# A DLRM tower on one core: the ids of the later lookup sets are spread during the second set's lookups instead of the first's

## The chip, the cores and the metric

The kernel runs on one NeuronCore of a Trainium2 chip. The metric is the device time of one execution in microseconds, lower is better. Engines are called PE (TensorE), DVE (VectorE), ACT (ScalarE), POOL (GpSimd) and SP (the queue that only issues transfers here).

## What is computed

For 512 samples, 39 embedding rows of 32 numbers are fetched from 39 tables, each by its own id. For each of the 741 pairs (i, j) of the 39 rows a bilinear form with its own 32x32 matrix gives one number; these 741 numbers and 16 dense inputs pass through three dense layers.

```
e = stack([tbl_f[ids[:, f]] for f in range(39)], axis=1)       # 512 x 39 x 32
z = einsum('bpc,apc,bpa->bp', e[:, ROW], w, e[:, COL])         # 741 pairs
h = concatenate([z, dense_ctx], axis=1)                        # 757
h = maximum(h @ W_top1 + b_top1, 0)                            # 512
h = maximum(h @ W_top2 + b_top2, 0)                            # 256
y = h @ W_top3
```

## The kernel before

The 39 fields are sorted by table size and put into ten blocks of four fields (the last has three). A block's 4x32 numbers fill the 128 partitions, the batch of 512 lies along the free axis. Blocks 0, 1, 3 and 4 ("look" blocks, sets 0 to 3, 16 fields with tables of 1000 or 1250 rows) are looked up on PE; the other six ("gather" blocks) are fetched row by row with 92 indirect transfers that POOL issues one after the other (line 374), 16 for a full block, and are then turned on PE (`turn`, line 621).

**A lookup set.** The tables of a set lie in SBUF as 125 partitions with 8 (sets 0 and 1) or 10 (sets 2 and 3) chunks. Ahead of its lookups a set needs three things:

- its ids on all 128 partitions. `spread_ids(s, h)` (line 593) does half a set with two matmuls: the stationary operand has 16 rows and 128 equal columns that are one only in the wanted field's row, the moving operand is the 16x512 array of ids in fp16. ACT copies the two results into `half_ids_sb` (`halve_ids`, line 418). There are eight half sets, `("ids", s, h)`.
- its tables split into three bf16 parts; DVE makes the second and third (`take_rests`, line 484, and `take_lows`, line 489).
- a one-hot array for each chunk, made by DVE (`make_one_hots`, line 499) from `half_ids_sb` and a mark per partition. Four buffers exist. DVE makes three ahead, and the lookup in place i of the list has DVE make one-hot i+3, which waits until lookup i-1 has used the buffer. The first one-hot of a set waits for both halves of the set's ids.

`look(s, c)` (line 605) is then 12 matmuls, three parts by four fields, four of which run side by side in the array (128x32 tiles). After the last chunk ACT copies the block to `e_sb` (line 443).

**The pairs.** `contract` (line 642) multiplies up to two units of pair tiles with `w_sb` into a ring of three double PSUM buffers, `u_ps`; DVE multiplies each with the other factor (`multiply`, line 511), and `add_up` (line 658) sums over partitions on PE into `z_ps`. `fill` (line 675) does parts of the first dense layer, whose results POOL adds (line 384). `place_dense` (line 549) puts the dense inputs into their rows.

**The order** of the work of PE, ACT and DVE is one list, `STEPS`, that `plan_steps` writes out by hand: each engine goes through it and takes its own part of each step. The beginning of the list is what the change rewrites. A half set of ids takes a slot of the same PSUM ring as the units, and waits until the entry three places earlier in the list `ENTRIES` has been read (`wait_for_slot`).

**The start on PE.** PE first runs `warm_up(8)`: eight 128x128x512 matmuls on a zeroed array (line 581), results not used. Then come the three half sets (0,0), (0,1), (1,0), then, inside the branch for the first lookup, `warm_up(4)`, then the lookups. The remaining five half sets stand one each after lookups 2 to 6 of set 0.

**The start on SP.** The queue issues the small ids (`short_ids`, 32 KB), the ids of the gathered fields (`ids`, 46 KB), on which all gathers wait, then `spreading` (64 KB: 16 partitions with 16x128 fp16 numbers each, the stationary operands of `spread_ids`), then the weights.

Of the kernel before, what the change touches and what calls it, by code (L numbers as in the profile page):

```python
# [6 lines left out]
BATCH = 512  # L7
# [5 lines left out]
LANES = 128  # L13
# [12 lines left out]
LOOK_BLOCKS = [n for n, kind in enumerate(KINDS) if kind == "look"]  # L26
GATHER_BLOCKS = [n for n, kind in enumerate(KINDS) if kind == "gather"]
LOOKED_UP = QUAD * len(LOOK_BLOCKS)
TABLE_PARTS = 125
SET_ROWS = [1000, 1000, 1250, 1250]  # L30
SET_CHUNKS = [rows // TABLE_PARTS for rows in SET_ROWS]
# [52 lines left out]
RING = 3  # L84
# [32 lines left out]
def plan_steps():  # L117
    steps = []
    looked = [0] * len(LOOK_BLOCKS)
    summed = [0]  # L120
    filled = [0]
    turned = [GATHER_BLOCKS[0]]

    def look(s, count):
        for _ in range(count):
            steps.append(("look", s, looked[s]))
            looked[s] += 1
            if looked[s] == SET_CHUNKS[s]:
                steps.append(("keep", LOOK_BLOCKS[s]))

    def spread(*halves):
        for h in halves:
            steps.append(("ids", h // 2, h % 2))

    def contract(n, k):
        if k < len(GROUPS[n]):
            steps.append(("group", GROUPS[n][k]))

    def add_up(last):
        while 2 * summed[0] + 1 <= last - 3:  # L140
            steps.append(("sum", summed[0]))
            summed[0] += 1

    def group(n, k):
        contract(n, k)
        add_up(GROUPS[n][min(k, len(GROUPS[n]) - 1)][-1])

    def fill(last, count):
        for _ in range(count):
            c = FILLS[filled[0]][2] if filled[0] < len(FILLS) else Z_CHUNKS  # L150
            if c < Z_CHUNKS - 1 and 2 * Z_LAST_ROUND[c] + 1 <= last - 3 - FILL_LAG:
                steps.append(FILLS[filled[0]])
                filled[0] += 1

    spread(0, 1, 2)
    look(0, 2)
    spread(3)
    for h in range(4, 2 * len(LOOK_BLOCKS)):
        look(0, 1)
        spread(h)  # L160
    look(0, SET_CHUNKS[0] - looked[0])
    steps.append(("dense",))
    group(0, 0)
    look(1, 8)
    group(1, 0)
    look(2, 1)
    steps.append(("turn", turned[0]))
    group(1, 1)
    look(2, 1)
    for k in range(3):  # L170
        group(2, k)
        look(2, (3, 3, 2)[k])
    for k in range(4):
        if k:
            look(3, 2)
        group(3, k)
        look(3, 1)
    for n in range(LOOK_BLOCKS[-1], BLOCKS):
        pairs = [units for units in GROUPS[n] if len(units) == 2]
        for k, units in enumerate(pairs):  # L180
            steps.append(("group", units))
            last = units[-1]
            if k == len(pairs) - 1 and len(GROUPS[n]) > len(pairs):
                last += 1
                steps.append(("group", [last]))
            add_up(last)
            if k >= len(pairs) - 1 - TURN_LEAD and turned[0] < n + 1 < BLOCKS and filled[0] % HALVES == 0:
                turned[0] = n + 1
                steps.append(("turn", n + 1))
                continue  # L190
            ahead = sum(len(g) == 2 for g in GROUPS[LAST_BLOCK]) - 1 - k if n == LAST_BLOCK else LANES
            fill(last, 2 if len(FILLS) - filled[0] > ahead + 1 and n == LAST_BLOCK else 1)
    while summed[0] < ROUNDS:
        steps.append(("sum", summed[0]))
        summed[0] += 1
    steps.extend(FILLS[filled[0]:])
    return steps
# [6 lines left out]
ENTRIES, SPARE_USES = [], []  # L204
# [26 lines left out]
def build(nc, tables, order, dense_t, ids, short_ids, set_tables, row_marks, w_slabs, w1, b1, w2, b2, w3,  # L231
# [3 lines left out]
    f16 = mybir.dt.float16  # L235
# [4 lines left out]
    with ExitStack() as stack:  # L240
# [6 lines left out]
        def sem(name):  # L247
# [32 lines left out]
        z_flat = z_sb[:].rearrange("p c b -> p (c b)")  # L280
        short_ids_sb = z_flat[0:LOOKED_UP, BATCH:2 * BATCH].bitcast(i32)
        narrow_ids_sb = z_flat[0:LOOKED_UP, 2 * BATCH:2 * BATCH + BATCH // 2].bitcast(f16)
        spreading_sb = z_flat[0:LOOKED_UP, 3 * BATCH:3 * BATCH + LOOKED_UP * LANES // 2].bitcast(f16).rearrange(
            "p (i m) -> p i m", m=LANES)
        warming_sb = rows_flat[:, (len(GATHER_BLOCKS) - 1) * BATCH:len(GATHER_BLOCKS) * BATCH].bitcast(bf16)

        u_ps = psum("u_ps", [LANES, RING, 2, BATCH])
# [32 lines left out]
        spreading_loaded = sem("spreading_loaded")  # L320
# [3 lines left out]
        warmed = sem("warmed")  # L324
# [12 lines left out]
        ids_halved = sem("ids_halved")  # L337
# [48 lines left out]
        @block.sync  # L386
        def _(sp):
            def load_w(n):
                first, end = SLAB_OF_BLOCK[n], SLAB_OF_BLOCK[n + 1]
                sp.dma_start(w_sb[:, first:end, :], w_slabs[:, first:end, :]).then_inc(w_loaded[n], 16)  # L390

            sp.dma_start(short_ids_sb, short_ids).then_inc(short_ids_loaded, 16)
            sp.dma_start(ids_sb[:], ids).then_inc(ids_loaded, 16)
            sp.dma_start(spreading_sb, spreading).then_inc(spreading_loaded, 16)
            load_w(0)
            load_w(1)
            sp.dma_start(dense_sb[:], dense_t).then_inc(dense_loaded, 16)
            sp.dma_start(placing_sb[:], placing).then_inc(dense_loaded, 16)
            sp.dma_start(identity_sb[:], identity).then_inc(identity_loaded, 16)
            sp.dma_start(summing_sb[:], summing).then_inc(summing_loaded, 16)  # L400
            for n in range(2, 6):
                load_w(n)
            sp.dma_start(w1_sb[:], w1).then_inc(w1_loaded, 16)
            for n in range(6, BLOCKS):
                load_w(n)
            sp.dma_start(b1_sb[:], b1).then_inc(tail_loaded, 16)
            sp.dma_start(w2_sb[:], w2.rearrange("(m p) n -> p m n", p=LANES)).then_inc(tail_loaded, 16)
            sp.dma_start(w3_sb[:], w3).then_inc(tail_loaded, 16)
            sp.dma_start(b2_sb[:], b2).then_inc(tail_loaded, 16)
            sp.wait_ge(y_kept, 1)  # L410
            sp.dma_start(out, y_sb[0:LANES:DIM, :]).then_inc(stored, 16)
            sp.wait_ge(stored, 16)
# [130 lines left out]
        def _(pe):  # L543
# [9 lines left out]
            def wait_for_slot(p):  # L553
                if p < RING:
                    return
                kind, k = ENTRIES[p - RING][:2]
                if kind == "unit":
                    pe.wait_ge(multiplied, k + 1)
                elif kind == "ids":
                    pe.wait_ge(ids_halved, p - RING + 1)  # L560
                else:
                    pe.wait_ge(blocks_kept, k + 1)

# [15 lines left out]
            def warm_up(count):  # L579
                for _ in range(count):  # L580
                    last = nc.tensor.matmul(spare_ps[:], warming_sb[:, 0:LANES], warming_sb[:, LANES:LANES + BATCH],  # L581
                                            start=True, stop=True)
                return last

            def spread_ids(s, h):
                p = ENTRY["ids", s, h]
                wait_for_slot(p)
                if p == 0:
                    pe.wait_ge(spreading_loaded, 16)
                    pe.wait_ge(ids_narrowed, 1)  # L590
                for half in range(2):
                    item = QUAD * s + 2 * h + half
                    last = nc.tensor.matmul(u_ps[:, p % RING, half, :], spreading_sb[:, item, :], narrow_ids_sb,  # L593
                                            start=True, stop=True)
                last.then_inc(ids_spread, 1)

# [81 lines left out]
                    last.then_inc(partials_made, 1)  # L678

            pe.wait_ge(warming_cleared, 1)  # L680
            warm_up(8)
            for step in STEPS:
                if step == ("look", 0, 0):
                    warm_up(4).then_inc(warmed, 1)
                if step[0] == "ids":
                    spread_ids(step[1], step[2])
                elif step[0] == "dense":
                    place_dense(DENSE_CHUNKS[0])
                elif step[0] == "look":
                    look(*step[1:])  # L690
                elif step[0] == "turn":
                    turn(step[1])
                elif step[0] == "group":
                    contract(step[1])
                elif step[0] == "sum":
                    add_up(step[1])
                elif step[0] == "fill":
                    fill(step)
# [7 lines left out]
            for m in range(M1):  # L706
                pe.wait_ge(hidden1_kept, m + 1)
                for n in range(M2):
                    last = nc.tensor.matmul(hidden2_ps[n], w2_sb[:, m, LANES * n:LANES * (n + 1)],  # L709
                                            hidden1_sb[:, m, :], start=m == 0, stop=m == M1 - 1)  # L710
# [96 lines left out]
```

## Time and profile before

| | us |
|---|---|
| median of 3 runs | 193.38 |
| lowest, highest of them | 188.65, 196.78 |
| the profiled execution, its own time | 189.86 |
| its span, first to last instruction | 188.1 |
| PE busy in the span | 176.4 (94%) |
| DVE busy | 150.3 (80%) |
| POOL busy | 112.9 (60%) |
| ACT busy | 36.8 (20%) |

All rows come from the profiled execution. Its own time is 1.76 us more than the span. The times of the runs lie 8 us apart. Busy shares are averages over a start in which tables and ids are brought in, a stretch of lookups, and a long stretch of pair work; a row of one stretch says more about a change there than the average. Matmuls overlap their neighbours, so a matmul's own duration is longer than its distance to the next; distances between starts are used for costs.

### The profile page before, as it was taken

The numbers are of one execution on the slowest core, as the hardware profiler recorded it, in microseconds if no ns is written. First come the engines' busy times: TensorE is split into PE (matmuls) and PEld (weight loads), VectorE is DVE, ScalarE is ACT, GpSimd is POOL, SyncE is SP. The second block draws the span as 40 slices with busy tenths as digits, with TensorE's granted clock in tenths as the row PEclk, the third lists the DMA queues.
The fourth block names the chain that finished last, engine by engine and source line by source line (L and its number), as shares of the span: only waits on it lengthen the run. The fifth ranks groups of instructions, "written<-read, shape, count | busy, mean of one in ns | idle before, by whom it ended". The sixth has DMA issues, their size and how long they took to land.

```text
span 188.1 us, 3814 instructions
## 1 busy us (share of the span) xinstructions
PE 176.4 (94%) x1620; PEld 56.6 (30%) x1620; DVE 150.3 (80%) x146; ACT 36.8 (20%) x55; POOL 112.9 (60%) x112
## 2 busy tenths in 40 slices
PE   6899995996899899999999999999999999999994
PEld 2222332341243222332223232233223223234440
DVE  3587799999999689798999889999998866775500
ACT  2518302000100120120212021112115121122503
POOL 0678777878878777777777777789320232535200
PEclk9999999999999999999999999999999999999999
DMA  6999940100000010110000100110000000000000
GB/s 192 368 354 402 394 133 10 14 14 13 13 16 14 11 17 13 15 14 14 14 14 14 17 14 11 17 14 0 2 3 0 3 0 0 3 0 0 5 0 0
DMA packets 6793, 10.13 MB, mean 54 GB/s; under 512 B 2676, under 2 KB 5192, under 8 KB 6648
## 3 DMA queue, kind: packets, MB, share of 16 engines
q1 hardware_dynamic: 3112, 6.00, 8.9%
q0 software_dynamic: 2944, 1.51, 5.1%
q10 hardware_dynamic: 720, 2.37, 3.6%
q8 instruction: 13, 0.21, 0.5%
q14 instruction: 4, 0.03, 0.1%
HBM read 9.88 MB, written 0.00 MB: 53 GB/s over the span
## 4 chain that ended last, share of the span: by engine, by line
PE 81%; DVE 12%; DMA 2%; issue 2%; ACT 1%; SPq 0%; DVEq 0%
PE u_ps L642 28%; PE z_ps L658 23%; PE spare_ps L675 9%; PE spare_ps L605 8%; DVE product_sb L511 6%; DVE one_hot_sb L499 5%; PE u_ps L709 4%; PE u_ps L593 3%; DMA z_sb<-in_spreading 2%; PE u_ps L703 2%; PE spare_ps L621 2%; DVE rest_sb L484 1%; PE z_ps L549 1%; PE spare_ps L581 1%; ACT e_sb L443 1%
## 5 line engine op out<-in xcount | busy, mean ns | idle before, releaser
L511 DVE TENSOR_TENSOR product_sb<-u_ps,e_sb 128x1024 f32<-128x1024 f32 x95 | 111.7, 1218 | 16.7 <-PE u_ps L642 16.4
L374 POOL DMA_INDIRECT rows_sb<-in_tbl,ids_sb x92 | 92.4, 1004 | 32.7 <-issue 27.7
L642 PE MATMUL u_ps<-e_sb,w_sb 32*128 32x512 f32 (+2 forms) x368 | 59.9, 638 | 3.7 <-ACT e_sb L443 2.4
L658 PE MATMUL z_ps<-product_sb,summing_sb 128*32 128x512 f32 x380 | 50.3, 603 | 0.0
L499 DVE TENSOR_SCALAR one_hot_sb<-half_ids_sb,row_marks_sb 128x2048 bf16<-128x2048 f16 x36 | 25.6, 756 | 4.1 <-ACT half_ids_sb L418 2.1
L642 PEld LDWEIGHTS u_ps<-e_sb,w_sb 32*128 32x128 f32 (+2 forms) x368 | 17.1, 183 | 27.7 <-DVE product_sb L511 17.9
L675 PE MATMUL spare_ps<-z_sb,w_sb 128*32 128x256 f32 x320 | 23.7, 379 | 0.0
L384 POOL TENSOR_TENSOR partial_sb<-rest_sb,partial_sb 128x512 f32<-128x512 f32 x6 | 7.7, 1276 | 20.8 <-ACT rest_sb L432 20.8
L658 PEld LDWEIGHTS z_ps<-product_sb,summing_sb 128*32 128x32 f32 x380 | 8.0, 108 | 35.3 <-DVE product_sb L511 22.0
L384 POOL TENSOR_TENSOR partial_sb<-table_sb,partial_sb 128x512 f32<-128x512 f32 x10 | 12.6, 1276 | 9.2 <-ACT table_sb L432 9.1
L605 PE MATMUL spare_ps<-one_hot_sb,table_sb 128*32 128x512 bf16 x144 | 14.8, 397 | 2.8 <-DVE one_hot_sb L499 2.7
L675 PEld LDWEIGHTS spare_ps<-z_sb,w_sb 128*32 128x32 f32 x320 | 10.5, 110 | 20.5 <-issue 19.1
L605 PE MATMUL spare_ps<-one_hot_sb,rest_sb 128*32 128x512 bf16 x144 | 14.7, 393 | 0.0
L605 PE MATMUL spare_ps<-one_hot_sb,low_sb 128*32 128x512 bf16 x144 | 14.7, 393 | 0.0
L432 ACT ACTIVATE table_sb<-spare_ps 128x512 f32<-128x512 f32 x10 | 6.0, 596 | 28.5 <-PE spare_ps L675 28.5
L418 ACT ACTIVATE half_ids_sb<-u_ps 128x1024 f16<-128x1024 f32 x8 | 8.0, 1024 | 9.3 <-PE u_ps L593 9.3
L443 ACT ACTIVATE e_sb<-spare_ps 128x512 f32<-128x512 f32 x4 | 2.4, 597 | 37.1 <-PE spare_ps L605 37.1
L605 PEld LDWEIGHTS spare_ps<-one_hot_sb,table_sb 128*32 128x32 bf16 x144 | 4.1, 97 | 15.0 <-DVE one_hot_sb L499 6.4
L451 ACT ACTIVATE z_sb<-z_ps 128x512 f32<-128x512 f32 x6 | 3.6, 597 | 21.0 <-PE z_ps L658 21.0
L709 PE MATMUL u_ps<-rows_sb,w_sb 128*128 128x512 f32 x16 | 7.1, 597 | 0.0
L432 ACT ACTIVATE rest_sb<-spare_ps 128x512 f32<-128x512 f32 x6 | 3.6, 597 | 17.2 <-PE spare_ps L675 17.2
L581 PE MATMUL spare_ps<-rows_sb 128*128 128x512 bf16 x12 | 5.5, 629 | 1.5 <-DVE rows_sb L514 1.5
(36 smaller groups left out, 72.0 us busy)
## 6 DMA issues: line engine op xcount, KB each, us to landing
w_sb<-in_w SPq DMA_DIRECT2D x1, 1536.0 KB, 11.6
rows_sb<-in_tbl,ids_sb POOLq DMA_INDIRECT x92, 2.4
table_sb<-in_set ACTq DMA_DIRECT2D x2, 640.0 KB, 7.3
table_sb<-in_set ACTq DMA_DIRECT2D x2, 512.0 KB, 4.3
w_sb<-in_w_slabs SPq DMA_DIRECT2D x1, 640.0 KB, 16.5
w_sb<-in_w_slabs SPq DMA_DIRECT2D x1, 576.0 KB, 15.2
w_sb<-in_w_slabs SPq DMA_DIRECT2D x1, 512.0 KB, 14.3
w_sb<-in_w SPq DMA_DIRECT2D x1, 512.0 KB
```

The source lines that it names most:

```text
L374: pool.indirect_dma_start(rows_sb[:, g, t, q, :], None, tables[k], bass.IndirectOffsetOnAxis(ap=ids_sb[:, t, k:k + 1], axis=0),).then_inc( ...
L384: pool.tensor_tensor(partial_sb[:, m, :], stage(k), partial_sb[:, m, :], ALU.add).then_inc(parts_added, 1)
L418: act.activation(half_ids_sb[:, s, 2 * BATCH * h:2 * BATCH * (h + 1)], u_ps[:, ENTRY["ids", s, h] % RING].rearrange("p t b -> p (t b)"), A ...
L432: act.activation(stage(k), spare_ps[:], ACT.Copy).then_inc(parts_staged, 1)
L499: dve.tensor_scalar(one_hot_sb[:, i % HOT_SLOTS], half_ids_sb[:, s, :], row_marks_sb[:, mark:mark + 1], None, ALU.is_equal).then_inc(one_h ...
L511: dve.tensor_tensor(product_sb[:, k % PRODUCT_SLOTS], u_ps[:, ENTRY["unit", k] % RING], factor, ALU.mult).then_inc(multiplied, 1)
L581: last = nc.tensor.matmul(spare_ps[:], warming_sb[:, 0:LANES], warming_sb[:, LANES:LANES + BATCH], start=True, stop=True)
L605: last = nc.tensor.matmul(spare_ps[DIM * q:DIM * (q + 1), :], table_of(s, part)[:, q, c, :], one_hot_sb[:, i % HOT_SLOTS, BATCH * q:BATCH ...
L642: last = nc.tensor.matmul(u_ps[:, ENTRY["unit", k] % RING, half, :], w_sb[row:row + rows, slab, :], moving, start=True, stop=True, tile_po ...
L658: last = nc.tensor.matmul(z_ps[DIM * group:DIM * (group + 1), :], summing_sb[:, DIM - row:2 * DIM - row], product_sb[:, (t // 2) % PRODUCT ...
L675: last = nc.tensor.matmul(spare_ps[rows, batch], w1_sb[:, c, columns], z_sb[:, c, batch], start=half == 0, stop=half == HALVES - 1, tile_p ...
L709: last = nc.tensor.matmul(hidden2_ps[n], w2_sb[:, m, LANES * n:LANES * (n + 1)], hidden1_sb[:, m, :], start=m == 0, stop=m == M1 - 1)
```

## The change

The beginning of `STEPS` is rewritten. The half sets (0,0), (0,1), (1,0) stay first; the four matmuls on zeros become a step of their own behind them; the half set (1,1) follows these, so that it now stands ahead of the first lookup. Then all eight lookups of set 0 run with nothing in between. The other four half sets, (2,0) to (3,1), stand after the first four lookups of set 1. The first warm-up has seven matmuls instead of eight. The stationary operand of `spread_ids` is now one column of a 16x16 identity, read with step zero as 128 columns, so `spreading` shrinks from 64 KB to 16 rows of 32 bytes; SP issues it ahead of `ids`. `wait_for_slot` counts the half sets by their own number, since they no longer stand in the first places of the ring.

```diff
     spread(0, 1, 2)
-    look(0, 2)
+    steps.append(("warm", 4))
     spread(3)
-    for h in range(4, 2 * len(LOOK_BLOCKS)):
-        look(0, 1)
-        spread(h)
-    look(0, SET_CHUNKS[0] - looked[0])
+    look(0, 8)
     steps.append(("dense",))
     group(0, 0)
-    look(1, 8)
+    for h in range(4, 2 * len(LOOK_BLOCKS)):
+        look(1, 1)
+        spread(h)
+    look(1, SET_CHUNKS[1] - looked[1])
     group(1, 0)
...
-        spreading_sb = z_flat[0:LOOKED_UP, 3 * BATCH:3 * BATCH + LOOKED_UP * LANES // 2].bitcast(f16).rearrange(
-            "p (i m) -> p i m", m=LANES)
+        spreading_sb = z_flat[0:LOOKED_UP, 3 * BATCH:3 * BATCH + LOOKED_UP // 2].bitcast(f16)
...
             sp.dma_start(short_ids_sb, short_ids).then_inc(short_ids_loaded, 16)
+            sp.dma_start(spreading_sb, spreading).then_inc(spreading_loaded, 16)
             sp.dma_start(ids_sb[:], ids).then_inc(ids_loaded, 16)
-            sp.dma_start(spreading_sb, spreading).then_inc(spreading_loaded, 16)
...
-                kind, k = ENTRIES[p - RING][:2]
+                kind, k, *half = ENTRIES[p - RING]
...
-                    pe.wait_ge(ids_halved, p - RING + 1)
+                    pe.wait_ge(ids_halved, 2 * k + half[0] + 1)
...
-                    last = nc.tensor.matmul(u_ps[:, p % RING, half, :], spreading_sb[:, item, :], narrow_ids_sb,
+                    last = nc.tensor.matmul(u_ps[:, p % RING, half, :], spreading_sb[:, item:item + 1].broadcast_to([LOOKED_UP, LANES]), narrow_ids_sb,
...
-            warm_up(8)
+            warm_up(7)
             for step in STEPS:
-                if step == ("look", 0, 0):
-                    warm_up(4).then_inc(warmed, 1)
-                if step[0] == "ids":
+                if step[0] == "warm":
+                    warm_up(step[1]).then_inc(warmed, 1)
+                elif step[0] == "ids":
...
-        "spreading": np.repeat(np.eye(LOOKED_UP, dtype=np.float16)[:, :, None], LANES, axis=2),
+        "spreading": np.eye(LOOKED_UP, dtype=np.float16),
```

## Rows read from the trace of the kernel before

**Rows 1.** Busy time by stretch: stretch, length, then each engine's busy time.
```profile
24.00:47.00 23.00, 18.62 (x232) 6.32 (x220) 22.93 (x26) 1.19 (x2) 17.82 (x18) 1.00 0.15 31
47.00:188.00 141.00, 136.19 (x1232) 43.99 (x1232) 111.90 (x103) 25.75 (x43) 80.24 (x78) 1.00 0.05 9
```
**Rows 2.** The chain that ended last, in order of time: start us, us, what.
```profile
1.66 4.20 DMA z_sb<-in_spreading
...
5.91 2.74 PE u_ps L593 x6
8.64 1.82 PE spare_ps L581 x4
...
16.04 0.53 PE u_ps L593 x2
16.57 0.76 PE spare_ps L605 x12
...
20.57 0.99 PE z_ps L549 x8
21.56 1.08 PE u_ps L642 x4
...
22.67 1.22 DVE product_sb L511
23.89 3.32 DVE one_hot_sb L499 x5
...
32.12 2.27 DVE product_sb L511 x2
...
47.08 1.52 PE spare_ps L605 x24
```
**Rows 3.** PE's matmuls in order of time: start us, us, what, idle before.
```profile
1.46 3.59 PE L581 MATMUL spare_ps<-rows_sb 128*128 128x512 bf16 x8 [1.46 <-DVE rows_sb L514]
...
10.57 0.62 PE L605 MATMUL spare_ps<-one_hot_sb,table_sb 128*32 128x512 bf16 x4
...
12.65 0.66 PE L605 MATMUL spare_ps<-one_hot_sb,low_sb 128*32 128x512 bf16 x4
...
13.91 0.40 PE L605 MATMUL spare_ps<-one_hot_sb,table_sb 128*32 128x512 bf16 x4
...
27.71 0.39 PE L605 MATMUL spare_ps<-one_hot_sb,low_sb 128*32 128x512 bf16 x4
28.89 1.14 PE L642 MATMUL u_ps<-e_sb,w_sb 32*128 32x512 f32 x8 [0.80 <-ACT e_sb L443]
...
31.71 0.66 PE L621 MATMUL u_ps<-identity_sb,rows_sb 128*128 128x128 f32 x4
```
**Rows 4.** DVE's instructions in order of time, during set 0's lookups.
```profile
9.02 2.74 DVE L499 TENSOR_SCALAR one_hot_sb<-half_ids_sb,row_marks_sb 128x2048 bf16<-128x2048 f16 x4 [2.10 <-ACT half_ids_sb L418]
...
16.80 1.20 DVE L484 TENSOR_TENSOR rest_sb<-table_sb 128x1024 f32<-128x1024 f32 x1
...
19.18 2.17 DVE L499 TENSOR_SCALAR one_hot_sb<-half_ids_sb,row_marks_sb 128x2048 bf16<-128x2048 f16 x3
```
**Rows 5.** ACT's instructions in order of time: the first three half sets.
```profile
6.97 2.85 ACT L418 ACTIVATE half_ids_sb<-u_ps 128x1024 f16<-128x1024 f32 x3 [4.05 <-PE u_ps L593]
```
**Rows 6.** SP's issues in order of time.
```profile
1.21 0.41 SPq L393 DMA_DIRECT2D ids_sb<-in_ids  x1
```
**Rows 7.** Transfers: what, count, size, median us from issue to landing.
```profile
rows_sb<-in_tbl,ids_sb POOLq DMA_INDIRECT x92, 2.4
...
z_sb<-in_short_ids SPq DMA_DIRECT2D x1, 32.0 KB, 2.7
...
row_marks_sb<-in_row_marks ACTq DMA_DIRECT2D x1, 9.0 KB, 3.6
```
**Rows 8.** POOL's gathers in order of time: the first and the sixteenth.
```profile
5.45 1.19 POOL L374 DMA_INDIRECT rows_sb<-in_tbl,ids_sb  x1 [5.00 <-DMA ids_sb<-in_ids]
...
25.67 1.02 POOL L374 DMA_INDIRECT rows_sb<-in_tbl,ids_sb  x1 [0.30 <-issue]
```

## The prediction

> **What bounds the kernel now.** I read the stretches first, then the chain of waits, then each engine in time over the first 33 us. After 47 us PE is busy 136 of 141 us, so that part is PE's own work, and whatever happens ahead of it only shifts it [rows 1]. From 24 to 47 us DVE is busy 22.93 of 23 us. The chain says the same: it leaves PE at 22.67, where DVE multiplies unit 0, and comes back to PE at 47.08 [rows 2]. So the question is when DVE can begin its unbroken run at 22.67; each microsecond won there should arrive at the end, if nothing in set 1's part takes it back.
>
> What sets 22.67 is a PE chain: spreading lands at 5.86, six spreading matmuls, four matmuls on zeros, eight lookups with five half sets between them, the dense inputs and unit 0 [rows 2, 3]. DVE waits meanwhile: 2.10 us for the first ids [rows 4], 1.3 us ahead of 22.67 (19.18 + 2.17 = 21.35), and smaller waits between one-hots.
>
> **PE's clock in this stretch.** Eight matmuls on zeros take 3.59 us, 0.45 us each, the 1.2 GHz level. The four side by side of a lookup start 0.42 us apart up to 12.65 (10.57 to 12.65 are five such steps), a lookup 1.27 us; from 13.91 on the quartets start 0.22 us apart, a lookup 0.65 us, the 2.4 GHz level [rows 3]. So the level rose near 13.4. Before it PE had worked from 5.91 with no more than 0.1 us idle: 2.7 us of 16-row matmuls, 1.9 us on zeros, then 2.7 us of lookups. The first two did not bring the rise by the time the lookups began.
>
> **The change, part by part.**
>
> *The transfer of spreading.* It is issued at 1.21 instead of 1.66 [rows 6, 2] and is small. Its landing is not shown: the 32 KB of ids landed 2.7 us after issue, the 9 KB of marks in short rows 3.6 us, the old transfer 4.2 us [rows 7, 2]. That gives 3.9, 4.8 or 5.4. Marks are nearest in kind (short rows), short ids in place on the queue; I take the middle of these two, 4.4. The Trainium skill (DMA: Bandwidth & Descriptors, Specifications) says that pieces under 512 B cost a read-modify-write; by that the 32-byte rows gain nothing per row and the landing would be at the marks' 4.8, 0.2 us later than my sum.
>
> *Seven matmuls on zeros for eight.* They end at 1.46 + 7 x 0.45 = 4.6 instead of 5.05. So spreading starts at 4.6 (5.4 at worst), not 5.91. ACT's first three copies follow at one per 0.95 us [rows 5]: 1.06 us after the start, so two are ready at 7.6 and DVE's first one-hot starts there instead of 9.02. Its table work ended at 6.92, the waits of rows 4 start there; this is no bound.
>
> *Half set (1,1) ahead of the lookups.* Two more matmuls at the low level, 0.9 us. PE: 4.6 + 2.7 + 1.9 + 0.9 = 10.1 minus overlaps of about 0.1, so the first lookup starts at 10.0 instead of 10.57. One-hot 0 is ready at 8.3, so only PE counts. The slot that it needs was read by ACT by 6.6.
>
> *Set 0's lookups without spreading.* At the high level a half set cost 0.53 us and lengthened the lookup beside it from 0.65 to 0.76 [rows 2]. Five of them leave: 3.2 us. If the clock rises at 13.4 as before, 2.7 lookups are done by then and 5.3 x 0.65 = 3.5 us remain, so set 0 ends at 16.9 instead of 20.5. But then DVE is the nearer bound: one-hot 7 waits for lookup 3, done at 14.4, and for one-hot 6 before it, so it ends at 15.2; table parts of set 1, 2.4 us (16.80 to 19.18 [rows 4]), end at 17.6; three one-hots, 2.1 us, end at 19.7. Unit 0 is ready at 16.9 + 0.99 + 1.08, say 19.1 with its waits [rows 2]. So DVE begins at 19.7 instead of 22.67: **3.0 us**.
>
> *Four half sets among set 1's lookups.* They cost PE 4 x 0.64 = 2.6 us, in a stretch where it had slack: set 1 ended at 28.1 and its first units, made from 28.89, waited for DVE until 32.12 [rows 2, 3]. Set 1 now starts at 19.1, goes at 1.29 us a pair for four pairs (24.3), four lookups more to 26.9, ACT's copy, units from 27.9 and ready from 28.5. DVE's run from unit 0 to unit 1 took 32.12 - 22.67 = 9.45 us, so it comes to 29.2. One new wait: one-hot 15 needs the fourth lookup's buffer, used at 23.9, where DVE is there at 19.7 + 1.22 + 4 x 0.66 = 23.6. That gives **0.3 us** back. The halves of set 2 are copied by 22.6, DVE wants them at 27.4; covered. Without DVE's own work as cover the four would cost their 2.6 us.
>
> *ids behind spreading on SP.* One issue later, 0.45 us. POOL's first gather moves from 5.45 to 5.9, and the sixteenth lands at 25.67 + 2.4 + 0.45 = 28.5 [rows 7, 8]; its turn now comes at about 29.7 (31.71 before [rows 3]), a margin of 1.2 us. Later turns have several us. Taken as nothing. If gathers came later than that, their lateness minus 1.2 would be lost.
>
> **The sum.** 3.0 - 0.3 = 2.7 us against the profiled execution: 189.86 - 2.7 = 187.2. That execution is 3.5 us below the median of 193.38, and its lookups were lucky in one thing that the change touches. In the old order lookups alternate with 16-row matmuls from 13.25 on. Had the level not risen in the short run of lookups before, it could have stayed low: 8 x 1.27 + 5 x 0.9 = 14.7 us from 10.57 puts set 0's end at 25.2 instead of 20.5, or 194.6 in all. The runs lie between 188.65 and 196.78, and no other place of this trace has so much at stake. In the new order eight lookups stand in one run, so the level should rise within it. If it comes halfway, near 16.8, set 0 ends at 18.6, unit 0 is ready at 20.7, and the gain against the profiled execution is 1.9: 188.0. I forecast the median at **187.9**.
>
> The Trainium skill (TensorE: Matmul & The Clock Gate, The HAM clock gate) says the point of the rise is variable from run to run, because the chip's watching does not start with the kernel. One trace can't show this; by that rule the old runs would scatter between 189 and 195 and the new ones between 187 and 188.3, and without it both would stand 2.7 apart.
>
> **Rivals.**
> - *The scatter has another cause.* For it: no row shows a second level history. All runs move by 2.7: 193.38 - 2.7 = 190.7, which is -1.4%. Chance 0.20.
> - *The gain does not reach the end.* Spreading lands at 5.4, one-hot 15 and the gathers are late, set 1's end becomes PE-bound. The slack there is only 29.2 - 28.5 = 0.7 us, which speaks for it; the rows' prices speak against. Gain 0 to 1: 192.4 to 193.4 at the median. Chance 0.14.
> - *Slower: the clock stays low over both sets.* PE's work ahead of the lookups is now seven matmuls on zeros, eight 16-row ones and four on zeros; if the lookups didn't bring the rise by their end at 10.0 + 10.2 = 20.2, dense and unit 0 at the low level end at 24.3, then 4 x 2.17 + 4 x 1.27 = 13.8 us of set 1 end at 38.1 instead of 28.1. Less the 2 us of slack that is 8 us: 198 (+2.4%). It decides if the level is still low at 20 us. Against it: 2.7 us of lookups sufficed in the trace. Chance 0.05.
> - *The clock rises earlier*, before the first lookup: DVE would be the only bound after 7.6 us, unit 0 at about 18, gain 4.5: 185.4. This is part of my forecast's range.
>
> **Numbers.** Forecast 0.61 (187.9, own range 185.5 to 189.3), the others 0.20, 0.14, 0.05. The range reaches to the second case: 185.5 to 191.8. About 2% is what a measurement of this kernel can tell from no change; here that is 3.9 us, so the forecast lies only 1.6 us beyond it at the median, and part of its chance goes to within 2%: faster 0.55, same 0.39, slower 0.06.
>
> **What would show it.** The first spreading matmul near 4.6; first lookup near 10.0; no spreading between set 0's lookups; DVE's unit 0 near 19.7, unit 1 near 29.4; PE back in the chain from about 44.4; a rise of the clock between 13 and 17 us. Wrong if unit 0 is early but the 47.08 point has moved by less than 2 us (then set 1 or the gathers took it), if set 0's lookups are still 1.27 us each at their end, or if the new median stands above 190 with the trace as forecast, in which case my reading of the scatter fails.

## The result and the profile after

| | us |
|---|---|
| the new kernel, median of 8 runs | 187.69 (187.22 to 188.85) |
| the kernel before, median of 8 runs beside it | 191.53 (188.65 to 196.78) |
| ratio, with its 95% interval | 0.9918 (0.9888 to 0.9947) |
| the profiled execution after, its own time and span | 187.68, 185.8 |

The median came out 0.2 us from the forecast of 187.9, and against the profiled execution of before the new one is 2.18 us shorter where the sum had 2.7. The ratio is another matter: -0.8%, where the forecast stood 2.8% below the old median. Every ratio in this document is formed after runs more than 1.5% above the fastest of their kernel are set aside, which here takes out the old runs above 191 us, four of the eight. What those runs are is the subject of the experiments.

The new chain of waits, in order of time (start, us, what):

```profile
1.21 3.67 DMA z_sb<-in_spreading
...
4.92 2.74 PE u_ps L592 x6
7.66 1.82 PE spare_ps L580 x4
9.48 0.96 PE u_ps L592 x2
10.44 6.99 PE spare_ps L604 x96
17.43 0.99 PE z_ps L548 x8
18.41 1.06 PE u_ps L641 x4
19.48 0.76 PE spare_ps L604 x12
20.24 0.53 PE u_ps L592 x2
...
24.18 0.75 DVE one_hot_sb L498
...
29.85 2.27 DVE product_sb L510 x2
...
44.81 1.53 PE spare_ps L604 x24
```

These lines answer to [rows 2]: spreading lands 0.98 us earlier, all 96 matmuls of set 0's lookups stand in one piece of 6.99 us, and the point at which the chain returns to PE has moved from 47.08 to 44.81, 2.27 us. After it nothing changed: 188.1 - 47.08 and 185.8 - 44.81 are both 141.0. The chain now stays on PE for longer, to 24.16, through set 1's first four lookups and the half sets between them. DVE in order of time shows what that costs:

```profile
20.07 1.21 DVE L510 TENSOR_TENSOR product_sb<-u_ps,e_sb 128x1024 f32<-128x1024 f32 x1
21.20 3.73 DVE L498 TENSOR_SCALAR one_hot_sb<-half_ids_sb,row_marks_sb 128x2048 bf16<-128x2048 f16 x5
```

The five one-hots span 3.73 us. In the same view of before they spanned 3.40 (3.32 in the chain of [rows 2], which counts without the overlap), so one-hot 15 waited 0.33 us. PE around the rise of its clock, matmuls in order of time:

```profile
13.33 0.64 PE L604 MATMUL spare_ps<-one_hot_sb,rest_sb 128*32 128x512 bf16 x4
13.76 0.43 PE L604 MATMUL spare_ps<-one_hot_sb,low_sb 128*32 128x512 bf16 x4
14.02 0.39 PE L604 MATMUL spare_ps<-one_hot_sb,table_sb 128*32 128x512 bf16 x4
14.23 0.39 PE L604 MATMUL spare_ps<-one_hot_sb,rest_sb 128*32 128x512 bf16 x4
```

The distance of two starts falls from 0.43 us (the 1.2 GHz level) to 0.21 (2.4 GHz) near 13.8, some 0.4 us after the rise in [rows 3]. POOL's first and sixteenth gather:

```profile
5.81 1.09 POOL L373 DMA_INDIRECT rows_sb<-in_tbl,ids_sb  x1 [5.36 <-DMA ids_sb<-in_ids]
...
26.05 1.10 POOL L373 DMA_INDIRECT rows_sb<-in_tbl,ids_sb  x1 [0.30 <-issue]
```

Both are 0.36 to 0.38 us later than in [rows 8], and block 2's turn, at 29.99, did not wait for them.

### The profile page after: what moved, and what is told of

The parts are those of the page before. It is cut to its first block, busy times and chain, and to the rows that moved or that the text cites. A ratio compares the mean times of both kernels' runs of the same rounds, so it can differ in the third digit from the quotient of the medians.

```text
span 185.8 us, 3812 instructions
## 1 busy us (share of the span) xinstructions
PE 176.3 (95%) x1619; PEld 57.1 (31%) x1619; DVE 150.4 (81%) x146; ACT 36.8 (20%) x55; POOL 112.7 (61%) x112
## 4 chain that ended last, share of the span: by engine, by line
PE 83%; DVE 10%; DMA 2%; issue 2%; ACT 1%; SPq 0%; DVEq 0%
PE u_ps L641 28%; PE z_ps L657 23%; PE spare_ps L604 10%; PE spare_ps L674 9%; DVE product_sb L510 5%; PE u_ps L708 4%; DVE one_hot_sb L498 4%; PE u_ps L592 3%; DMA z_sb<-in_spreading 2%; PE u_ps L702 2%; PE spare_ps L620 2%; DVE rest_sb L483 2%; PE z_ps L548 1%; PE spare_ps L580 1%; ACT e_sb L442 1%
## 5 line engine op out<-in xcount | busy, mean ns | idle before, releaser
L641 PE MATMUL u_ps<-copies_sb,w_sb 32*128 32x512 f32 x12 | 6.7, 640 | 0.0
```

The costliest lines, as they stand in the source:

```text
L641: last = nc.tensor.matmul(u_ps[:, ENTRY["unit", k] % RING, half, :], w_sb[row:row + rows, slab, :], moving, start=True, stop=True, tile_po ...
```

## The experiments

Theory 1 was that of the prediction: the scatter of the old times comes from where PE's clock rises, and an unbroken run of lookups fixes that. The rival was that the scatter comes from the transfers at the start. The experiments were measured in three batches, each on one chip, and the old kernel ran beside every batch and beside the new kernel: 82 runs in all, median 190.26. Medians of different batches are compared with that in mind. The old runs fall into groups:

| old kernel, us | runs | mean granted clock that the runs list |
|---|---|---|
| 187.0 to 188.9 | 21 | 0.989 to 0.991 |
| 189.2 to 190.9 | 25 | mostly 0.998, 0.999 |
| 191.9 to 193.4 | 6 | 0.973 to 0.982 |
| 194.2 to 195.3 | 12 | 0.947 to 0.956 |
| 196.5 to 197.6 | 18 | 0.939, or 0.998 and 0.999 |

(The clock is listed for 74 of them. Two of the second group have 0.982 and two 0.991; one of the first has 1.0.) The mean counts only from the first change of level that the trace recorded. So I read 0.999 at 197 us as a run whose first rise came very late, and 0.939, a mean that 24 us at half clock in 195 would give, as one that rose, fell back and stayed low. This is a reading: of the old kernel only the one execution at 189.86 has a trace. In what follows a history is the sequence of levels (1.2 or 2.4 GHz) that a run went through, and an early rise is one at 5 to 6 us, ahead of the lookups.

**Order only.**

```diff
     spread(0, 1, 2)
-    look(0, 2)
+    steps.append(("warm", 4))
     spread(3)
-    for h in range(4, 2 * len(LOOK_BLOCKS)):
-        look(0, 1)
-        spread(h)
-    look(0, SET_CHUNKS[0] - looked[0])
+    look(0, 8)
     steps.append(("dense",))
     group(0, 0)
-    look(1, 8)
+    for h in range(4, 2 * len(LOOK_BLOCKS)):
+        look(1, 1)
+        spread(h)
+    look(1, SET_CHUNKS[1] - looked[1])
```

> The new list of steps alone; eight and four matmuls on zeros, the 64 KB transfer and its place behind ids stay as before. Theory 1 (the scatter of the kernel before is where PE's clock rises, and the unbroken run of lookups fixes that): all runs lie within 1.5 us of each other, near 188.3 (the new kernel's 187.7 plus some 0.6 to 1.0 for the later landing of spreading), unit 0 near 21. Rival 2 (the scatter comes from the transfers at the start, and the small transfer cured it): runs scatter over 5 us or more as before, median near 190.5.

Measured: median 187.79, 11 runs, 186.76 to 189.51; ratio to before 0.9948 (0.9895 to 1.0). The order of steps alone removes every run above 190, with the old transfer in place. The rival is refuted on this side, though the runs lie 2.75 us apart, not within the 1.5 expected. In the trace (186.84) the first six spreading matmuls take 1.46 us where [rows 2] has 2.74: it had an early rise, fell back near 9 us and rose again at 12.4. The median is within 0.1 us of the new kernel's 187.69, so the small transfer and the seventh zero bought little by the medians; the three runs with a mean clock of 0.998 to 1.0, the history nearest to the new kernel's, stand at 188.19 to 189.51.

**Transfer only.**

```diff
+            sp.dma_start(spreading_sb, spreading).then_inc(spreading_loaded, 16)
             sp.dma_start(ids_sb[:], ids).then_inc(ids_loaded, 16)
-            sp.dma_start(spreading_sb, spreading).then_inc(spreading_loaded, 16)
...
-        "spreading": np.repeat(np.eye(LOOKED_UP, dtype=np.float16)[:, :, None], LANES, axis=2),
+        "spreading": np.eye(LOOKED_UP, dtype=np.float16),
```

> The small transfer ahead of ids alone, the old list of steps. Theory 1: the scatter stays (188 to 196), the fastest runs 0 to 1 us under those of before. Rival 2: the scatter goes, all runs near 188 to 189.

Measured: 13 runs, median 189.04, and they scatter as before: seven up to 189.04, two near 191, four from 195.88 to 196.77. The fastest is 0.28 us under the fastest old run beside it (188.22); the ratio is 0.9962 (0.9925 to 0.9999). The trace (191.11) shows two things that I had not reckoned with. Stretches of this kernel (stretch, length, busy time of PE, PE's loads, DVE, ACT, POOL, then granted clock):

```profile
5.00:8.40 3.40, 2.41 (x11) 0.77 (x10) 2.58 (x4) 2.78 (x3) 2.19 (x2) 1.00 0.99 371
8.40:11.80 3.40, 3.23 (x26) 1.01 (x26) 3.11 (x6) 0.07 (x1) 2.79 (x3) 0.50 1.05 363
11.80:13.40 1.60, 1.60 (x20) 0.40 (x22) 0.80 (x2) 1.02 (x1) 1.30 (x2) 0.99 1.14 436
...
45.00:53.00 8.00, 6.80 (x52) 2.02 (x56) 6.67 (x9) 0.60 (x1) 6.17 (x7) 0.57 0.09 14
```

The clock was up from 5 us, after the first eight matmuls on zeros, to 8.4. It fell back after six 16-row matmuls, four on zeros and a wait of 1.16 us, and rose again within the lookups. And it fell a second time at 46 us, behind a wait of PE:

```profile
42.34 1.06 PE L657 MATMUL z_ps<-product_sb,summing_sb 128*32 128x512 f32 x8
45.42 0.40 PE L604 MATMUL spare_ps<-one_hot_sb,table_sb 128*32 128x512 bf16 x4 [2.01 <-DVE one_hot_sb L498]
...
48.48 2.09 PE L641 MATMUL u_ps<-e_sb,w_sb 32*128 32x512 f32 x8 [0.78 <-ACT e_sb L442]
```

The eight matmuls at 48.48 take 2.09 us where [rows 3] has 1.14. DVE starts unit 0 at 20.80 here, 1.9 us before that of [rows 2], so a span of 186.2 was to be had; it is 189.2. PE returned to the chain at 45.42, still 1.66 us early; nearly all of the 3 us was lost behind that point, where the clock was low up to 52.6.

**Alternation from the start.**

```diff
-    look(0, 2)
+    look(0, 1)
     spread(3)
```

> The kernel before with one lookup instead of two ahead of the first of the five half sets, so that lookups and 16-row matmuls alternate from the start. Theory 1: the level stays at 1.2 GHz in most runs until the alternation ends near 24 us; lookups 1.27 us each in the trace until then, most runs 193 to 197, few near 189. Rival 2 (clock not the cause): the same times and scatter as before, level up near 13.5 in the trace.

Measured: six runs, 194.42 to 198.32, none lower; ratio 1.0312 (1.0254 to 1.0369). One lookup moved behind a half set costs 3%. PE in order of time:

```profile
22.75 0.62 PE L605 MATMUL spare_ps<-one_hot_sb,table_sb 128*32 128x512 bf16 x4
...
25.71 0.64 PE L605 MATMUL spare_ps<-one_hot_sb,rest_sb 128*32 128x512 bf16 x4
26.14 0.64 PE L605 MATMUL spare_ps<-one_hot_sb,low_sb 128*32 128x512 bf16 x4
...
29.12 0.40 PE L605 MATMUL spare_ps<-one_hot_sb,table_sb 128*32 128x512 bf16 x4
...
37.52 0.45 PE L605 MATMUL spare_ps<-one_hot_sb,table_sb 128*32 128x512 bf16 x4 [0.91 <-DVE one_hot_sb L499]
37.73 0.66 PE L605 MATMUL spare_ps<-one_hot_sb,rest_sb 128*32 128x512 bf16 x4
```

Starts are 0.43 us apart up to the end of set 0 at 26.6, although PE has not been idle since 10.9. DVE reaches unit 0 at 29.24 instead of 22.67. At 37.7 the level fell again, behind a wait of only 0.91 us, and came back near 41.5. That fall brings the mean clock to 0.991, the figure that the early rise also gives, so the mean alone does not tell which history a run had.

**Seven matmuls on zeros in the kernel before.**

```diff
-            warm_up(8)
+            warm_up(7)
```

> The kernel before with seven matmuls on zeros at the start instead of eight, nothing else. Theory A (its runs near 188.5 are those in which the eight zeros alone brought an early rise): the runs near 188.5 are gone, the rest lie near 189.7 and from 192 up, median 190 to 195. Rival B (the two groups have another cause): both groups stay, 188.3 to 188.8 and 189.5 to 190.

Measured: 13 runs, median 190.85 (188.3 to 197.55), ratio 1.0065 (1.0011 to 1.012). One run stands at 188.3, six from 189.5 to 190.9, six above. The faster group has one run in 13 instead of 21 in 82, a difference that can be chance, and early rises were not gone: the profiled execution, 194.64, had one. Its stretches (columns as above):

```profile
5.00:13.00 8.00, 6.15 (x36) 1.82 (x36) 5.99 (x8) 2.85 (x3) 6.05 (x6) 0.69 1.04 358
13.00:22.00 9.00, 9.00 (x56) 1.71 (x56) 5.03 (x7) 4.10 (x4) 7.17 (x7) 0.50 1.03 406
22.00:30.00 8.00, 8.00 (x90) 2.36 (x92) 4.12 (x6) 1.62 (x2) 6.17 (x7) 0.81 0.49 148
```

and PE in order of time:

```profile
5.88 1.46 PE L593 MATMUL u_ps<-z_sb 16*128 16x512 f16 x6 [1.25 <-DMA z_sb<-in_spreading]
7.28 1.22 PE L581 MATMUL spare_ps<-rows_sb 128*128 128x512 bf16 x4
9.47 0.62 PE L605 MATMUL spare_ps<-one_hot_sb,table_sb 128*32 128x512 bf16 x4 [0.97 <-DVE one_hot_sb L499]
...
12.15 1.03 PE L593 MATMUL u_ps<-z_sb 16*128 16x512 f16 x2
```

Here is the long low stretch that the prediction only assumed, behind an early rise that it did not have: six spreading matmuls at the high level (1.46 us), then a fall near 8, lookups and half sets alternating at the low level (a pair 2.36 us) with PE fully busy from 13 to 22, and a rise only near 25, in set 0's last lookups. Apart from the number of zeros it is the old kernel, and its mean clock, 0.955, is that of the old runs at 194.2 to 195.3.

**128 rows in the old order.** The spreading matmuls run over 128 rows, 112 of them zero, for the same 512 columns; base is the transfer-only kernel.

```diff
-        spreading_sb = z_flat[0:LOOKED_UP, 3 * BATCH:3 * BATCH + LOOKED_UP // 2].bitcast(f16)
+        spreading_sb = z_flat[:, 3 * BATCH:3 * BATCH + LOOKED_UP // 2].bitcast(f16)
...
+            dve.memset(padded_ids, 0.0).then_inc(ids_padded, 1)
+            dve.wait_ge(ids_padded, 1)
             dve.wait_ge(short_ids_loaded, 16)
-            dve.tensor_copy(narrow_ids_sb, short_ids_sb).then_inc(ids_narrowed, 1)
+            dve.tensor_copy(narrow_ids_sb[0:LOOKED_UP], short_ids_sb).then_inc(ids_narrowed, 1)
...
-        "spreading": np.eye(LOOKED_UP, dtype=np.float16),
+        "spreading": np.eye(LANES, LOOKED_UP, dtype=np.float16),
```

> The old list of steps with the small transfer, and the spreading matmuls run over 128 rows, of which 112 are zero, in the same time. Theory 1 in its narrow form (it is the 16-row matmuls that keep the level low): the level is up before the first lookup or in its first microseconds, the scatter falls to under 1.5 us, runs near 187 to 188. If the clock matters but the rows do not: scatter as before with the trace's first rise after the first lookups. Rival 2: scatter as in the transfer-only kernel, whatever that is.

Measured: 12 runs, median 188.01 (186.21 to 190.86), ratio 0.9914 (0.9871 to 0.9957). No run is above 191, where the transfer-only kernel, measured beside it, had six of 13 at 190.8 or more, four of them above 195. In its trace the level is high from 6 us through all of set 0, half sets in between, and a wait of 1.23 us ahead of the first lookup did not end it. The scatter of 4.6 us is more than the 1.5 expected. What made its slowest run, the traced one, is another thing, the gathers (PE in order of time):

```profile
31.97 1.08 PE L624 MATMUL u_ps<-identity_sb,rows_sb 128*128 128x128 f32 x4 [3.18 <-DMA rows_sb<-in_tbl,ids_sb]
32.99 2.08 PE L645 MATMUL u_ps<-e_sb,w_sb 64*128 64x512 f32 x4
```

ids had landed 7.3 us after issue, the gathers began at 9.2 and block 2's turn waited 3.18 us. By then the clock had fallen, as the next line shows: four matmuls in 2.08 us.

**Eight matmuls on zeros in the new kernel.**

```diff
-            warm_up(7)
+            warm_up(8)
```

> The new kernel with eight matmuls on zeros at the start instead of seven. Theory A (the eighth closes the gap ahead of the spreading matmuls, so that in some runs the level is up already near 5 us, as in the traces of the order-only and transfer-only kernels; with seven this never comes): about half of the runs near 186.8, the others near 187.7, median 187.0 to 187.5. Rival B (the eighth costs its time or nothing): all runs as the new kernel, 187.2 to 188, none below.

Measured: 12 runs, median 187.42 (185.28 to 189.21), ratio 0.9867 (0.9818 to 0.9916). Two runs stand at 185.3, two at 186.8 to 186.9, five at 187.2 to 188.3, three at 189.1 to 189.2, so neither theory has the picture right. The traced run, 186.80, has the early rise: the row of its stretch from 8.4 to 11.8 us has a granted clock of 0.54, behind 1.00. The two at 185.3 have a mean clock of 1.0 and no trace; a rise that did not fall back would fit, but is not shown. The rise brings its own bill: with unit 0 at 18.26, PE waited 1.5 us for the gathers.

**One matmul on zeros instead of four in the new kernel.**

```diff
-    steps.append(("warm", 4))
+    steps.append(("warm", 1))
```

> The new kernel with one matmul on zeros ahead of the first lookups instead of four. Theory A (the lookups themselves bring the rise): first lookup near 9.0 instead of 10.4, level up about 1 us earlier on average, unit 0 near 19.2, runs near 186.8. Rival B (the four zeros are what the rise needs): level up later, up to 17 us, unit 0 at 20.5 or later, runs at or above 187.7 with more scatter.

Measured: 12 runs, median 188.24 (186.26 to 190.02), ratio 0.9925 (0.9871 to 0.9979). Half of the runs, 186.3 to 187.7, are near where theory A has them; the other half stands at 188.8 to 190.0 with a mean clock of 0.964 to 0.982, which is some low stretch after the first rise. Only a run of the first kind was traced, so where that stretch lies is open. And that trace, 186.26, has the early rise, with seven zeros at the start (PE in order of time):

```profile
4.79 1.63 PE L592 MATMUL u_ps<-z_sb 16*128 16x512 f16 x6 [0.16 <-DMA z_sb<-in_spreading]
...
8.66 0.62 PE L604 MATMUL spare_ps<-one_hot_sb,table_sb 128*32 128x512 bf16 x4 [1.39 <-DVE one_hot_sb L498]
```

The six spreading matmuls took 1.63 us where the new kernel's took 2.74, so part of its speed comes from there and not from the three zeros left out. Inconclusive as a test, and not a gain.

**No zeros at the start of the new kernel.**

```diff
-            warm_up(7)
```

> The new kernel without its first seven matmuls on zeros. Theory A (with seven they end too early to bring a rise, and the rise comes in set 0's lookups either way): 187.5 to 188, as the new kernel. Rival B (they shorten the way to the rise): first rise later, up to 1 us slower on average.

Measured: 12 runs, median 187.70 (187.09 to 188.54), ratio 0.9916 (0.9881 to 0.9951). The same time and about the same scatter as the new kernel, and in its trace the first rise comes at the same place, near 13.8: the first seven matmuls bought nothing there. Its first spreading matmul ran at 4.83, so the late landing of spreading, and not the zeros, sets that start.

**128 rows in the new order**, eight zeros at the start; then **the same with spreading issued from ACT's queue**.

```diff
+            pool.memset(z_flat[:, 3 * BATCH:3 * BATCH + LOOKED_UP // 2], 0.0).then_inc(spreading_padded, 1)
+            pool.memset(padded_ids, 0.0).then_inc(ids_padded, 1)
...
-            sp.dma_start(spreading_sb, spreading).then_inc(spreading_loaded, 16)
+            sp.wait_ge(spreading_padded, 1)
+            sp.dma_start(spreading_sb[0:LOOKED_UP], spreading).then_inc(spreading_loaded, 16)
```

> The new kernel with eight zeros at the start and the spreading matmuls over 128 rows (112 of them zero, cleared by POOL ahead of the transfer). Theory A (what PE does between 1.5 and 10 us decides the rise; with all rows in use it comes before the first lookup in every run): level up by 9 us, lookups 0.65 us from the first, unit 0 near 18.2, unit 1 near 28; the turn of block 2 then waits for the gathers up to 0.8 us: 186 in all. Rival B (rows make no difference to the level): trace and times as the eight-zeros kernel.

> The same with the small spreading transfer issued from ACT's queue behind the first table, so that SP issues ids second again. Theory C (the gathers are what limits the early clock kernel next): POOL starts near 5.4 instead of 5.8, the wait for gathers at block 2's turn shrinks by 0.4 us, 0.3 to 0.5 us faster than the kernel before it in this call. Rival: no difference, DVE's run of one-hots and units sets the end either way.

Measured: 185.53 (185.12 to 187.24, ratio 0.9841, 0.9770 to 0.9911) and 185.70 (185.36 to 187.51, ratio 0.9852, 0.9780 to 0.9925), six runs each. Both medians are 2 us under that of the new kernel, which was measured apart; with eight zeros, beside them, it had 187.42. In the first, lookups run at the high level from the first one, DVE starts unit 0 at 17.41, and what PE waits for are one-hots and gathers (PE in order of time):

```profile
8.50 0.40 PE L611 MATMUL spare_ps<-one_hot_sb,table_sb 128*32 128x512 bf16 x4 [0.82 <-DVE one_hot_sb L504]
...
28.59 0.63 PE L627 MATMUL u_ps<-identity_sb,rows_sb 128*128 128x128 f32 x4 [1.67 <-DMA rows_sb<-in_tbl,ids_sb]
```

The second kernel has the last pair of lines on ACT's queue. Its POOL started at 5.10 instead of 5.97, yet its sixteenth gather landed no earlier, since single gathers took up to 1.56 us, and PE's turn came at 28.81, behind a wait of 1.55 us. Theory C's gain of 0.3 to 0.5 did not come. The pair is not a clean test: in this trace the level rose only near 7 us and the first lookup came at 8.88 instead of 8.50.

**The turn behind unit 3**, on the first of these.

```diff
-    steps.append(("turn", turned[0]))
     group(1, 1)
+    steps.append(("turn", turned[0]))
```

> The 128-row kernel in the new order, with the turn of block 2 behind unit 3 instead of ahead of it. Theory C (the 1.7 us that PE waits for the sixteenth gather at 28.6 delays unit 3 and with it DVE): the wait falls to about 0.6 us, DVE takes unit 3 at once, 0.7 to 1.2 us faster than the 128-row kernel: 184.5. Rival: block 2's turn then delays group (2,0) by as much, no gain, 185.5.

Measured: 185.39 (185.33 to 185.93, six runs), ratio 0.9820 (0.9779 to 0.9860). The wait shrank as expected and came back a few steps later (PE in order of time):

```profile
28.73 0.63 PE L627 MATMUL u_ps<-identity_sb,rows_sb 128*128 128x128 f32 x4 [0.66 <-DMA rows_sb<-in_tbl,ids_sb]
...
31.17 1.14 PE L648 MATMUL u_ps<-e_sb,w_sb 32*128 32x512 f32 x8 [1.04 <-DVE product_sb L516]
```

With the turn behind unit 3 in the ring, unit 5 takes unit 3's slot instead of the turn's, so group (2,0) waits until DVE has read unit 3. The rival had the right outcome, by another road. The scatter, 0.6 us in six runs, is the smallest of all kernels.

## Why the prediction was right and wrong

**Right: the path.** DVE's start at unit 0 came to 20.07 (19.7 predicted), its start at unit 1 to 29.8 (29.4), the return of the chain to PE to 44.81 (44.4); one-hot 15 waited 0.33 us (0.3). The turn had its margin, and what DVE won reached the end in full.

**A size that was off.** The landing of the small spreading transfer. I took 3.2 us between two rows; it took 3.67, beside 3.6 for the marks in short rows [rows 7]. By the rule of the Trainium skill (DMA: Bandwidth & Descriptors, Specifications), that pieces under 512 B cost a read-modify-write, the landing would come at the marks' 4.8 and not at the 4.4 of the sum. It was at 4.88, which agrees with that time and does not show the mechanism. So the first spreading matmul ran at 4.92 instead of 4.6, which is 0.3 of the missing 0.5 us, and the first lookup came at 10.4 instead of 10.0.

**Luck in the time.** With the rise near 13.4 the sum was 187.2; the rise came near 13.8, and the run took 187.68. The forecast of 187.9 had 0.7 us more for a rise halfway through set 0, near 16.8, which the trace does not have. That surplus and the 0.5 us that the sum missed nearly cancel, so the 0.2 us overstates how good the sum was.

**Right: what the scatter is.** Lookups that alternate with 16-row matmuls can stay at 1.2 GHz to the end of set 0. The alternation and the seven-zeros traces show it, and order alone or 128 rows alone takes those runs away. The rival of another cause falls. The rule of the Trainium skill (TensorE: Matmul & The Clock Gate, The HAM clock gate), that the point of the rise varies because the chip's watching of PE does not start with the kernel, would explain why runs of one program differ. The traces don't contradict it, but no program was traced twice: the first rise lies at 5 to 6 us in the order-only, transfer-only and seven-zeros traces, near 13.4 in that of before and near 27 in the alternation trace. I had the late end at 194.6; it is 197.6. A pair at the low level takes 2.36 us, not the 2.17 I added up, which over five pairs is 1 us; the rest is open.

**Wrong: the sum's last step, the base that the gain was held against.** I called the profiled execution lucky and set the new median against 193.38, a median of three, for a gain of 2.8%. This is the step that failed: it credited the change with the whole distance from the old median down. Two things were wrong with it. The old kernel's median over 82 runs is 190.26; three draws from groups that lie 8 us apart say little. And the ratio rests on the old runs below 191, two groups, near 188.5 and near 189.7. The profiled execution belongs to the second; against that, 187.68 / 189.86 is -1.1%, where the sum's 2.7 us made 1.4%.

The first group, a quarter of all runs, had no place in my picture. I take it for runs with an early rise: the order-only, transfer-only, eight-zeros, one-zero and seven-zeros traces all have one, and the mean clock of 0.99 fits, but no old run of this group was traced. The group lies about 1.2 us below the second. I counted a rise before the lookups only as a chance for the new kernel ("the clock rises earlier"), and in its eight runs, 187.22 to 188.85, nothing shows one, where the same kernel with eight zeros reaches 185.28. The price I had for it was good: with 128-row spreading matmuls, where the level was high ahead of the lookups, the median was 185.53 against my 185.4.

That seven zeros instead of eight are the reason is not shown: the old kernel with seven and the new one with a single zero ahead of the lookups, which also starts with seven, each have an early rise in their trace.

So the change gives 2.2 us against the like history, has no share of the early one in its eight runs, and removes the late ones, which the ratio does not see. By all eight runs of either kernel the medians differ by 2.0%.

**What stays open:** why the early rise comes in some runs only, and where the runs with a mean clock of 0.982 have their low stretch. Three traces show a later fall behind waits of PE (2.01 and 0.91 us for a one-hot, 3.18 us for gathers), but none is of the new kernel itself, whose wait of 1.81 us for a one-hot ahead of 44.81 brought no fall.

## What to carry to other kernels

When runs of one kernel lie in groups, find out which group the profiled execution is from, and hold a sum against that group and no other; a median of three may be from any. A change that takes away a bad history is worth its share of the runs, a change along the path is worth its microseconds, and the two must be forecast apart. And in this kernel 16-row matmuls between lookups were not neutral to the clock: look at the distance between starts, not at the busy share, to see at which level a stretch ran.

## What the runs showed of the hardware

- PE was 100% busy from 13 to 22 us at 1.2 GHz in the seven-zeros trace, with lookups (128 rows) and spreading matmuls (16 rows) in turn; with the spreading matmuls over 128 rows, 112 of them zeros, the first lookups ran at 2.4 GHz in all four traces, and not one of 30 runs stood above 191. The 128-row matmul took no longer (0.60 against 0.60 us for two at the high level).
- The level fell right behind a wait of 2.01 us near 46 us, within or behind one of 3.18 us near 30 us, and behind one of 0.91 us near 37.7; it did not fall behind waits of 1.81 us (new kernel) and 1.67 us (128 rows, new order). So the length of the last wait alone does not decide it. The matmuls behind the first two took nearly twice their time: 2.09 us instead of 1.14, and 2.08 instead of 1.13.
- The granted clock in a row of the profile reads 1.00 before the first recorded change, even where starts of 512-column matmuls lie 0.43 us apart. Before the first rise only the distances tell the level.
- A transfer of 0.5 KB in 32-byte rows landed 3.67 us after issue (new kernel), one of 64 KB on the same queue, one place later, 4.20 us (before) and 4.5 us (order only).
